# TensorE runs all products and key turns of the next pass in one row, then the later chunks of the state chain; packed diagonal copies written contiguously

### What does this kernel compute?

```python
# q, k, v: (B=8, T=256, H=8, 64); M = 8 modes; g, beta: (B, T, H, M)
qr = _l2norm(_rotary(q, cos, sin)) * scale
kr = _l2norm(_rotary(k, cos, sin))
def step(S, inp):
    q_t, k_t, v_t, b_g, b_beta = inp
    S = S * jnp.exp(b_g)[..., None, None]
    kv = jnp.einsum('mbhk,mbhkv->mbhv', k_t, S)
    dv = (v_t[None] - kv) * b_beta[..., None]
    S = S + k_t[..., :, None] * dv[..., None, :]
    o_t = jnp.einsum('mbhk,mbhkv->mbhv', q_t, S)
    return (S, o_t)
_, ys = jax.lax.scan(step, S0, (qt, kt, vt, gt, bt))
o = jnp.einsum('tmbhv,hm->bthv', ys, mode_w)
o = o * jax.nn.sigmoid((x @ Wg).reshape(B, T, H, DV))
return o.reshape(B, T, H * DV) @ Wo
```

### What does the change do?

In TensorE's order, the products and key turns of the next pass that stood between the steps of chunk two are now issued in one row (with `out_pairs` of chunk one inside it), and chunk two, whole, comes after them. The projection of gate and value moves up into chunk two. ScalarE packs both pairs of chunks before it touches chunk two. VectorE's reads of the products are ordered by half, the second rotation sum comes after the first half of chunk zero, and the additions for chunk two's state move into the inversion, at step 10; the gating of the output moves from step 16 to step 27. The packed diagonals change their layout: ScalarE now writes runs of adjacent elements, and VectorE's first 32 x 32 transpose reads them with a stride. All arithmetic stays.

```diff
@@ -506,7 +506,7 @@
         po = k.ps(ctx, "pO", [P, 2, T])
 
         spare = tmp[:, :, :, :].rearrange("p m a t -> p (m a t)")
-        diag = spare[:, 0:CB * CB].rearrange("p (t n) -> p t n", t=CB)
+        diag = spare[:, 0:CB * CB].rearrange("p (n t) -> p n t", t=CB)
         outer = spare[:, CB * CB:2 * CB * CB]
 
         sems = {}
@@ -741,38 +741,29 @@
                     if nxt:
                         products(nx, np_, 0, 0)
                         products(nx, np_, 0, 1)
-                    if cur:
-                        out_pairs(it, p, 1)
-                    if nxt:
                         products(nx, np_, 1, 0)
                         products(nx, np_, 1, 1)
                         turn_keys(nx, np_, 0)
                     if cur:
+                        out_pairs(it, p, 1)
+                    if nxt:
+                        products(nx, np_, 2, 0)
+                        turn_keys(nx, np_, 1)
+                        products(nx, np_, 2, 1)
+                        products(nx, np_, 3, 0)
+                        turn_keys(nx, np_, 2)
+                        products(nx, np_, 3, 1)
+                    if cur:
                         right_side(it, p, hp, 2)
                         out_state(it, p, 2)
                     if nxt:
-                        turn_keys(nx, np_, 1)
+                        gate_value(nx, np_, nxt[1])
                     if cur:
                         solve(it, p, 2, 0)
-                    if nxt:
-                        products(nx, np_, 2, 0)
-                    if cur:
                         carry(it, p, 2)
-                    if nxt:
-                        products(nx, np_, 2, 1)
-                        turn_keys(nx, np_, 2)
-                    if cur:
                         solve(it, p, 2, 1)
-                    if nxt:
-                        products(nx, np_, 3, 0)
-                    if cur:
                         state_step(it, p, 2)
-                    if nxt:
-                        products(nx, np_, 3, 1)
-                    if cur:
                         out_pairs(it, p, 2)
-                    if nxt:
-                        gate_value(nx, np_, nxt[1])
                     if after:
                         project(it + 2, p, after[1], isinstance(after[0], int))
                     if cur:
@@ -825,9 +816,11 @@
                     cp(gx[:, :], pk[:, 0:T], ACT.Exp, scale=-1.0).then_inc(S("gate_in"), 1)
                     cp(vt[p][:, :], pk[:, T:2 * T], ACT.Copy).then_inc(S("v_read"), 1)
 
-                def chunk(it, c):
+                def right_early(it, c):
                     act.wait_ge(S("right"), it * 4 + c + 1)
                     cp(r[:, :, :], pr[:, :, :], ACT.Copy).then_inc(S("r_early"), 1)
+
+                def chunk_rest(it, c):
                     act.wait_ge(S("solved0"), it * 4 + c + 1)
                     cp(w[:, :, :], pw[:, :, :], ACT.Copy).then_inc(S("w_early"), 1)
                     act.wait_ge(S("carried"), it * 4 + c + 1)
@@ -835,12 +828,16 @@
                     act.wait_ge(S("solved1"), it * 4 + c + 1)
                     cp(w[:, :, :], pw[:, :, :], ACT.Copy).then_inc(S("w_late"), 1)
 
+                def chunk(it, c):
+                    right_early(it, c)
+                    chunk_rest(it, c)
+
                 def pack_diagonals(n, p, pair):
 
                     act.wait_ge(S("pn_done"), n * 8 + 4 * pair + 4)
                     act.wait_ge(S("xr_done"), n * 2 + 2)
                     cs = slice(2 * pair, 2 * pair + 2)
-                    by_block = diag.rearrange("p t (c m) -> p c m t", c=NC)
+                    by_block = diag.rearrange("p (c m) t -> p c m t", c=NC)
                     for g in range(2):
                         for q in range(2):
                             rs = Q[g][q]
@@ -858,11 +855,13 @@
                         chunk(it, 1)
                     if nxt:
                         pack_diagonals(it + 1, 1 - p, 0)
+                        pack_diagonals(it + 1, 1 - p, 1)
                     if cur:
-                        chunk(it, 2)
+                        right_early(it, 2)
                     if nxt:
-                        pack_diagonals(it + 1, 1 - p, 1)
                         gate_value(it + 1, 1 - p)
+                    if cur:
+                        chunk_rest(it, 2)
                     if after:
                         squares(it + 2)
                     if cur:
@@ -925,12 +924,11 @@
                     v.tensor_tensor(xr[p][:, :, :, ts], xr[p][:, :, :, ts], tmp[:, :, :, :], ALU.add)\
                         .then_inc(S("xr_done"), 1)
 
-                def decayed(n, p, c):
-                    for i in range(2):
-                        dve.wait_ge(S("pair"), n * 8 + 2 * c + i + 1)
-                        ms = slice(4 * i, 4 * i + 4)
-                        v.tensor_tensor(pn[p][:, :, ms, C * c:C * c + C].rearrange("p a m t -> p m a t"), ps[:, i, :, :, :],
-                                        bc(dd[:, ms, c, :], 2, 2), ALU.mult).then_inc(S("pn_done"), 1)
+                def decayed(n, p, c, i):
+                    dve.wait_ge(S("pair"), n * 8 + 2 * c + i + 1)
+                    ms = slice(4 * i, 4 * i + 4)
+                    v.tensor_tensor(pn[p][:, :, ms, C * c:C * c + C].rearrange("p a m t -> p m a t"), ps[:, i, :, :, :],
+                                    bc(dd[:, ms, c, :], 2, 2), ALU.mult).then_inc(S("pn_done"), 1)
 
                 def keys(n, p, c):
                     dve.wait_ge(S("kturn"), n * 3 + c + 1)
@@ -971,10 +969,10 @@
                     xb = k.x[:, bass.ds(b * TPB, TPB), :]
                     v.tensor_tensor(xb, xb, xg[:, :, :], ALU.add)
 
-                def invert(n, p, between):
+                def invert(n, p, early, late):
 
                     dve.wait_ge(S("packed"), n * 2 + 2)
-                    v.transpose(blk[:, :, :], diag).then_inc(S("turned"), 1)
+                    v.transpose(blk[:, :, :], diag.rearrange("p n t -> p t n")).then_inc(S("turned"), 1)
                     dve.wait_ge(S("turned"), n + 1)
                     v.memset(blk[:, :, :].rearrange("p t s -> p (t s)")[:, 0:CB * CB:CB + 1], 1.0)
                     for j in range(1, CB - 1):
@@ -984,8 +982,10 @@
                                         blk[:, j:j + 1, 0:j].broadcast_to([P, later, j]), ALU.mult)\
                             .then_inc(S("outer"), 1)
                         dve.wait_ge(S("outer"), n * (CB - 2) + j)
-                        if j == CB // 2:
-                            between()
+                        if early and j == 10:
+                            early()
+                        if late and j == 27:
+                            late()
                         v.tensor_tensor(blk[:, j + 1:CB, 0:j], blk[:, j + 1:CB, 0:j], o, ALU.add)\
                             .then_inc(S("cleared"), 1)
                         dve.wait_ge(S("cleared"), n * (CB - 2) + j)
@@ -1009,22 +1009,25 @@
                         fade(it, p, 1)
                         state_next(it, 1)
                     if nxt:
-                        decayed(nx, np_, 0)
-                        decayed(nx, np_, 1)
+                        decayed(nx, np_, 0, 0)
                         rotate_sum(nx, np_, 1)
+                        decayed(nx, np_, 0, 1)
+                        decayed(nx, np_, 1, 0)
+                        decayed(nx, np_, 1, 1)
                         keys(nx, np_, 0)
+                        decayed(nx, np_, 2, 0)
                         keys(nx, np_, 1)
-                        decayed(nx, np_, 2)
+                        decayed(nx, np_, 2, 1)
+                        decayed(nx, np_, 3, 0)
                         keys(nx, np_, 2)
-                        decayed(nx, np_, 3)
+                        decayed(nx, np_, 3, 1)
                     if cur:
                         fade(it, p, 2)
-                        state_next(it, 2)
                     if nxt:
                         scale_by_prefix(nx, np_)
-                        finish = (lambda: gated(it)) if cur else (lambda: None)
-                        invert(nx, np_, finish)
+                        invert(nx, np_, (lambda: state_next(it, 2)) if cur else None, (lambda: gated(it)) if cur else None)
                     elif cur:
+                        state_next(it, 2)
                         gated(it)
                     if cur:
                         add_out(it, cur[0])
```

### What does the profiler show before the change?

One profiled execution on the slowest core, in us unless ns is written; L12 is line 12 of the kernel. 1 busy time (PEld: TensorE's weight loads), 2 busy tenths in 40 slices (PEclk: granted clock), 3 DMA queues, 4 the chain that ended last, 5 costly groups with the idle time before them and its releaser, 6 DMA issues. The chain is left out here.

```text
span 3765.6 us, 84621 instructions
## 1 busy us (share of the span) xinstructions
PE 2639.7 (70%) x36732; PEld 1970.7 (52%) x36732; DVE 2517.2 (67%) x3652; ACT 950.8 (25%) x1371; POOL 5.7 (0%) x29
## 2 busy tenths in 40 slices
PE   2167777777777777777777777777765799943188
PEld 1056556665665566656555666566554344432166
DVE  4767777776677777766777777677773555545944
ACT  1123322222232222222332222223221122211011
POOL 0000000000000000000000000000000000000000
PEclk6577767777776667777776777677766899966589
DMA  1401101120110012000100210101100355400055
GB/s 28 131 21 30 22 21 25 29 48 21 21 30 22 21 27 54 21 21 22 30 22 21 49 27 21 21 21 30 21 2 2 77 124 122 108 10 0 0 195 176
DMA packets 68653, 159.49 MB, mean 42 GB/s; under 512 B 8032, under 2 KB 48624, under 8 KB 56192
## 3 DMA queue, kind: packets, MB, share of 16 engines
q1 hardware_dynamic: 68304, 154.19, 16.4%
HBM read 145.06 MB, written 9.11 MB: 41 GB/s over the span
## 5 line engine op out<-in xcount | busy, mean ns | idle before, releaser
L683 PE MATMUL pW<-pair_r,pair_zt 32*32 32x64 f32 x8192 | 384.0, 261 | 484.5 <-DVE pair_zt L992 292.9
L683 PEld LDWEIGHTS pW<-pair_r,pair_zt 32*32 32x32 f32 x8192 | 338.7, 136 | 562.0 <-issue 556.9
L932 DVE TENSOR_TENSOR pair_pn<-pS,pair_dd 128x512 f32<-128x512 f32 x256 | 176.8, 691 | 538.5 <-PE pS L626 538.5
L848 ACT ACTIVATE pair_tmp<-pair_pn 32x512 f32<-32x512 f32 x256 | 279.4, 1092 | 470.2 <-DVE pair_xr L925 372.1
L626 PE MATMUL pS<-pair_xr 64*64 64x128 f32 x4096 | 367.0, 342 | 20.1 <-DVE pair_xr L925 18.7
L983 DVE TENSOR_TENSOR pair_tmp<-pair_blk 128x30 f32<-128x30 f32 (+14 forms) x960 | 317.0, 330 | 34.3
L989 DVE TENSOR_TENSOR pair_blk<-pair_blk,pair_tmp 128x30 f32<-128x30 f32 (+14 forms) x960 | 318.3, 332 | 32.0
L626 PEld LDWEIGHTS pS<-pair_xr 64*64 64x64 f32 x4096 | 315.2, 177 | 34.7 <-issue 31.8
L698 PEld LDWEIGHTS pR<-pair_w,pair_pn 32*32 32x32 f32 x4096 | 169.5, 136 | 168.0 <-issue 168.0
L720 PE MATMUL pO<-pair_pn,pair_w 64*64 64x64 f32 x4096 | 198.8, 267 | 25.3 <-ACT pair_w L836 24.9
L720 PEld LDWEIGHTS pO<-pair_pn,pair_w 64*64 64x64 f32 x4096 | 190.7, 181 | 30.7 <-issue 30.7
(11 more groups left out here) (354 smaller groups left out, 3926.7 us busy)
## 6 DMA issues: line engine op xcount, KB each, us to landing
pair_arow<-rows_a SPq DMA_DIRECT2D x64, 512.0 KB, 6.2
e_c<-comb SPq DMA_DIRECT2D x64, 512.0 KB, 6.1
pair_grow<-rows_g SPq DMA_DIRECT2D x64, 384.0 KB, 5.4
e_gr<-gates SPq DMA_DIRECT2D x16, 1024.0 KB, 6.3
e_w<-in_fc SPq DMA_DIRECT2D x32, 256.0 KB, 2.8
e_sr<-slotrows SPq DMA_DIRECT2D x16, 512.0 KB, 8.3
e_w<-in_moe SPq DMA_DIRECT2D x33, 192.0 KB, 2.3
pair_cos<-tab_cos SPq DMA_DIRECT2D x16, 256.0 KB, 9.5
```

Source lines behind the costliest of these rows:

```text
L683: last = mm(pw[rs, m, :], zt[p][rs, c * M + m, :], r[rs, m, :], start=True, stop=True)
L848: last = cp(by_block[rs, cs, :, :], src[:, cs, :, CB * q:CB * q + CB], ACT.Copy)
L932: v.tensor_tensor(pn[p][:, :, ms, C * c:C * c + C].rearrange("p a m t -> p m a t"), ps[:, i, :, :, :], bc(dd[:, ms, c, :], 2, 2), ALU.mult ...
```

### How long did it take before?

| | before |
|---|---|
| median of 3 runs | 3769.75 us |
| the profiled execution's own time | 3767.49 us |
| its span | 3765.6 us |
| TensorE matmul busy | 2639.7 us (70%) |
| VectorE busy | 2517.2 us (67%) |
| ScalarE busy | 950.8 us (25%) |
| mean granted TensorE clock | 0.734 |

### What was expected?

The prediction took a loop through VectorE (next pass's rotation, product reads, inversion) as the bound. Net 11 us per pass over 31 passes, 341 us, off 3769.75 gave about 3428 us, range 3350 to 3525.

### What happened to the run time?

Run time went down by 12.1%.

The changed kernel took 3315.47 us, the median of 4 runs (3306.0 to 3318.82), against 3769.03 us for the kernel before: a ratio of 0.8791, 95% interval 0.8772 to 0.8811, so 12.1% faster.

The account below looks back on a forecast made before the run.

Parts of the forecast that it names:

- the main term: Between first products and first transpose: with chunk two taken out, the inversion starts 10 to 14 us earlier per pass.
- the rivals: Follow-up experiments' other explanations of the gain: the dense row's higher clock, cheaper packing, or finer read order; no chances given.
- the length of the row: Next pass's products on TensorE: 12 to 22 us in one row, last read at 1521 to 1524 instead of 1535.4.
- The stalls: VectorE waits at steps 10 and 27 of the inversion for postponed chunks: 0 to 3 us expected.
- The strided read of the first transpose: First transpose on VectorE: about 0.7 us more than its 1.24 us.
- The cheaper packing of the diagonal blocks: Second packing, beside the prefix scaling: copies costing 1.09 us each should get cheaper; no size given.
- The way to the slower side: Row at 1.2 GHz with serial handoffs, 5 us stalls per pass: about 3925 us; chance of slower 0.03.

### Why the prediction missed: right mechanism, gain too small

I forecast about 3428 us with a range of 3350 to 3525; the kernel took 3315.47 us, below the range. The direction held, and so did the mechanism: VectorE waits for products that other work delays. The size of the main term did not.

**The main cause.** VectorE's loop sets the time. A pass's serial steps over its third time chunk (chunk two) stood on TensorE among the next pass's products, and VectorE waits for those products. I had said that half of chunk two's steps stood there; it was all but the last, about 11 us of TensorE and a gap of 3.28 us in the pass looked at. With the products in one row, the time from VectorE's first read of them to the end of its last fell from 28.25 to 12.78 us per pass, and its total idle time before these reads from 538.5 to 95.8 us over the run, 443 us against a gain of 454 us. Chunk two went under the inversion, where TensorE had been busy 11.5 of 25.5 us per pass before and is busy 21.4 of 27.0 us now, nearly for free. That the consumer has to move as well is shown by one run: with the row kept but VectorE's addition for chunk two's state put back ahead of the inversion, VectorE waited 10.4 us there and the kernel took 3645.21 us. For the row itself the evidence is the trace and what the rivals were worth: with the clock kept at the 2.4 GHz level, as told below, the old order still needed 23.16 us for the reads.

**The step that failed: the length of the row.** I gave the row 12 to 22 us of TensorE, between its price at the high and at the low clock level, and put the last read 16.4 to 19.4 us after the first product. It came after 14.8 us on average, with TensorE busy for 13.3 of them at a mean granted clock of 0.90. So the reads shrank by 15.47 us, where I had 11 to 14. The inversion's steps were to begin 10 to 14 us earlier, the slower first transpose already taken off. Counted from the pass's start (the second transpose of the pass before), the first transpose came 60.04 - 44.07 = 16.0 us earlier and the steps behind it 15.3 us. Of this the reads are 15.47 us. Another 0.76 us came from the state's addition, which I had not counted and which returns inside the inversion as 0.69 us; the stretch before the reads took back 0.26 us. I had seen both clock levels in the trace (0.51 where chunk two was interleaved, 1.00 where TensorE was busy throughout) and placed the row between them, although the gap ahead of chunk two's first solve, behind which the low one stood, goes away with the change. The rate of the row was to be read from dense stretches.

How much clock there was to gain in the old order is shown by the kernel before with that gap filled by 40 throw-away products: the granted clock behind it rose from 0.51 to 1.00 and the reads fell from 28.25 to 23.16 us, the kernel to 3612.45 us. So 5.1 us were clock. The other 10.4 us up to the changed kernel are chunk two's own work and hand-offs, the slower packing ahead of them and the order of the reads; their shares are estimates from single comparisons (2.6 us for the packing, 1.0 us for the order). The rule of the Trainium skill (TensorE: Matmul & The Clock Gate, Part 1) that "the default state is throttled, and activity releases the throttle" agrees with this run.

**The stalls.** I allowed 0 to 3 us per pass for waits at steps 10 and 27 of the inversion, where VectorE takes up chunk two's state and the output. They measured 0.10 and 0.16 us on average. This was the smaller miss, in the same direction. I gave chunk two about 8 us, and that was too little: in the pass shown it took 12.6 us, from 1510.53 to 1523.10. It was on time all the same because it starts while VectorE still reads and scales, and its state step ended only 0.4 us before VectorE came to step 10.

**What held.** The strided read of the first transpose was put at 0.7 us and cost 0.68 (1.24 to 1.92 us). The cheaper packing of the diagonal blocks came (1092 to 628 ns per copy). The Trainium skill (SBUF — State Buffer, section Door 1: The DMA port swizzle) says that accesses which go to a new 16-byte line each time pay for it; the copy's two durations agree. I had taken the packing as hidden beside the prefix scaling, and that was too little: with the old layout in the changed kernel the time was 3411.0 us, 95.5 us more. The addition at step 10 then waited 2.83 us per pass, because ScalarE packs ahead of chunk two's first copy. So the new layout is what kept the stalls near zero; it left the stretch of reads as it was (12.68 us).

**The way to the slower side** that I named, a row at the 1.2 GHz level that ends where it did before, with 5 us of stalls, did not occur: in none of the 31 passes did the reads take more than 14.3 us or the two stalls more than 2.6 us together.

**The finer order of the reads** was a small part: with VectorE's old order inside the row the kernel took 3346.79 us, 31 us more, and the reads 13.80 us.

### What carries over to other kernels?

When an engine that bounds the loop waits for a run of products, look at what else stands in the order of the engine that makes them, and move whatever has slack to where that engine idles; then move every consumer of the postponed work too, since one addition left in place gave back 330 of 454 us. Price the rearranged row at the clock of the dense stretches of the trace, not at the mean. And check that the engine between the two, here ScalarE with its packing, doesn't push the postponed chain past the point where it is wanted: 0.46 us more per copy, eight copies a pass, made the pass 3.0 us longer.

### What did the runs show of the hardware that I had not expected?

- Throw-away matmuls paid for themselves: filling a gap of 3.3 us in a tuned order made 31 passes 5.1 us shorter each. In the passes shown, the 16.6 us behind the gap, 12.9 of them at a granted clock of 0.51, became 10.6 us at 1.00.
- The same instructions in the same kernel took two very different times by clock: in the kernel before with the new layout, the reads of the first pass took 20.59 us at 0.97, and those of the next 25.99 us at 0.76. Both had the same idle gap of 1.45 us on TensorE; behind it the clock stayed at 1.00 in the one and was 0.50 in the other.
- A 32 x 32 block transpose of 128x1024 f32 took 1.24 us with a contiguous read and 1.92 us with a strided read; the other transpose, with a strided write, took 1.91 us in the kernel before and 1.93 us in the changed one. A ScalarE copy of 32x512 f32 took 1092 ns with elements written 128 bytes apart and 628 ns with runs of 32 elements.
